# Stage one of the second half run inside stage three of the first, and the result written in place

## What was changed

While the back of pair i-1 of half one runs in step i of stage three, the same step now also does stage one for pair i-1 of half two, in seven slots: a centring of four matmuls, a square on ScalarE, a sum and an addition of epsilon on VectorE, a power of -1/2 on GpSimd, and the normalising write to `zs` on VectorE. The slots use two PSUM banks of their own (5 and 6); in half one the mix and the final product go through three banks each in place of four. x for these slots comes through one spaced buffer `xs`, in two parts. The final result overwrites the pair's x in one of three buffers, and is stored from there; `mb` has one half in place of two. Convolution tables, the square buffer and the parts of `zs` and x2 lie in other places, and the order of the table loads follows from that. Step loops of ScalarE and VectorE in stage three are unrolled. Stage one of half one and stage two are otherwise as before.

```diff
+YBUF = 3
+SPLIT = GRP * GRP * RPC
...
-MIX_BANKS = (2, 3, 4, 5)
-FIN_BANKS = (5, 0, 1, 4)
+MIX_BANKS = ((2, 3, 4), (2, 3, 4, 5))
+FIN_BANKS = ((0, 1, 4), (5, 0, 1, 4))
+ONE_BANKS = (5, 6)
...
-        xb = [sb(f"xb{k}", [P, XROW]) for k in range(2)]
-        mb = sb("mb", [P, 2, N])
+        xball = sb("xball", [P, YBUF * N])
+        xb = [xball[:, q * N:(q + 1) * N] for q in range(YBUF)]
+        mb = sb("mb", [P, N])
+        xs = sb("xs", [P, XROW])
+        xw = [xs[:, :], xball[:, YBUF * N - XROW:YBUF * N]]
+        tabs01 = sb("tabs01", [P, 2 * (LM + L3)])
+        in_mb = mb[:, 0:2 * (LM + L3)]
+        pairs_of_tables = [t[:, q * (LM + L3):(q + 1) * (LM + L3)] for t in (tabs01, in_mb) for q in range(2)]
+        sq = tabs01[:, LM + L3:LM + L3 + 1024].rearrange("p (k n) -> p k n", k=2)
...
+                if not h:
+                    for p in range(2, PAIRS):
+                        sp.wait_ge(cent_ready, (p - 1) * GROUPS)
+                        sp.dma_start(spaced(p % 2), spaced_rows(slice(p * P, (p + 1) * P))).then_inc(xw_in[p % 2], 16)
+
+                    sp.wait_ge(cent_ready, PAIRS * GROUPS)
+                else:
+
+                    sp.wait_ge(y_ready, h * PAIRS * GROUPS)
+                for j in range(2, TBUF):
                     load_taps3(j, j)
                     load_tapsm(j, j)
+                sp.wait_ge(ss_ready, (h + 1) * PAIRS * GROUPS)
+                load_taps3(1, 1)
+                load_tapsm(1, 1)
+                for i in range(YBUF):
+                    if h:
+                        sp.wait_ge(stored[i], h * len(range(i, PAIRS, YBUF)) * 16)
+                    load_x(i)
...
+                def store(i):
+                    row = first_row + i * P
+                    sp.wait_ge(fin_kept, (h * PAIRS + i + 1) * GROUPS)
+                    sp.dma_start(out_rows[row:row + P, :], xb[i % YBUF]).then_inc(stored[i % YBUF], 16)
+
+                def reload_x(i):
+                    sp.wait_ge(stored[i % YBUF], x_uses(h, i))
+                    load_x(i + YBUF)
+
+                def load_xs(p, part):
+
+                    at = slice(0, SPLIT) if part == 0 else slice(SPLIT, H)
+                    row = (PAIRS + p) * P
+                    if p:
+                        sp.wait_ge(cent_ready, (PAIRS + p - 1) * GROUPS + (GRP, GROUPS)[part])
+                    sp.dma_start(spaced(0)[:, at, :], spaced_rows(slice(row, row + P))[:, at, :]).then_inc(xs_in[part], 16)
+
+                if h + 1 < HALVES:
+
+                    sp.wait_ge(conv_ready, (h + 1) * C)
+                    sp.wait_ge(pads_ready, 1)
+                    load_xs(0, 0)
+                    load_xs(0, 1)
+                for i in range(PAIRS):
+                    if h + 1 < HALVES and i + 1 < PAIRS:
+                        load_xs(i + 1, 0)
+                    if h + 1 < HALVES or i + 1 < PAIRS:
+                        store(i)
+                    if h + 1 < HALVES and i + 1 < PAIRS:
+                        load_xs(i + 1, 1)
+                    if i + YBUF < PAIRS:
+                        reload_x(i)
...
+                def one_root(p, slot):
+
+                    n = p * GROUPS + slot
+                    pool.wait_ge(var1_ready, n + 1)
+                    nc.gpsimd.tensor_tensor(out=rstd1[:, n % 2, :], in0=var1[:, n % 2, :], in1=minus_half(2 * GRP),
+                                            op=ALU.pow).then_inc(rstd1_ready, 1)
...
+                if not h:
+                    for p in range(PAIRS):
+                        centre(p // 2, p % 2)
+                else:
+
                     pe.wait_ge(fin_kept, h * PAIRS * GROUPS)
-                centre(0, 0)
-                centre(0, 1)
-                with pe.Fori(1, PAIRS // 2) as it:
-                    for kk in range(2):
-                        centre(it, kk)
...
+                    def centre_next(slot):
+
+                        if h + 1 == HALVES or not back:
+                            return
+                        mo = (i - 1) * GROUPS + slot
+                        if slot == 0:
+                            pe.wait_ge(xs_in[0], i * 16)
+                        if slot == GRP - 1:
+
+                            pe.wait_ge(xs_in[1], i * 16)
+                        if mo >= 2:
+                            pe.wait_ge(z_ready, (PAIRS + i - 1) * GROUPS + slot - 1)
+                        for rr in range(GRP):
+                            mm = nc.tensor.matmul(ps[:, ONE_BANKS[mo % 2], rr * P:(rr + 1) * P],
+                                                  xs[:, (GRP * slot + rr) * P:(GRP * slot + rr + 1) * P], cent, start=True, stop=True)
+                        mm.then_inc(cent_ready, 1)
...
+                        if g in (1, 3, 5):
+                            centre_next(g // 2)
...
+                        centre_next(3)
...
+                    for g in range(1, GROUPS):
+                        if front:
                             y_transposes(g)
                             gram(g - 1)
+                        if g in (1, 3, 5):
+                            centre_next(4 + g // 2)
...
+                    def square_next(slot):
+
+                        if h + 1 == HALVES or not back:
+                            return
+                        mo = (i - 1) * GROUPS + slot
+                        m = PAIRS * GROUPS + mo
+                        act.wait_ge(cent_ready, m + 1)
+                        act.wait_ge(ss_ready, m - 1)
+                        nc.scalar.activation(sq[:, mo % 2, :], ps[:, ONE_BANKS[mo % 2], :], ACT.Square).then_inc(sq_ready, 1)
...
-                            if h or not isinstance(i, int) or i:
-                                act.wait_ge(gnstat, n)
-                            if h or not isinstance(i, int) or i >= 2:
-
-                                act.wait_ge(stored[kk], stores(h, q))
+                        if g == 0 and n:
+                            act.wait_ge(gnstat, n)
+                        if n:
+
+                            act.wait_ge(y_ready, (n - 1) * GROUPS + g + 1)
                         act.wait_ge(mix_ready, n * GROUPS + g + 1)
-                        bank = ps[:, MIX_BANKS[g % len(MIX_BANKS)], 0:PIX]
-                        nc.scalar.activation(mb[:, kk, g * PIX:(g + 1) * PIX], bank, ACT.Copy,
+                        bank = ps[:, mix_banks[g % len(mix_banks)], 0:PIX]
+                        nc.scalar.activation(mb[:, g * PIX:(g + 1) * PIX], bank, ACT.Copy,
...
+                    def sums_next(slot):
+
+                        if h + 1 == HALVES or not back:
+                            return
+                        mo = (i - 1) * GROUPS + slot
+                        m = PAIRS * GROUPS + mo
+                        dve.wait_ge(sq_ready, m + 1)
+                        v.tensor_reduce(var1[:, mo % 2, :], sq[:, mo % 2, :].rearrange("p (q c) -> p q c", c=C), AX_X,
+                                        ALU.add).then_inc(ss_ready, 1)
+                        dve.wait_ge(ss_ready, m + 1)
+                        v.tensor_scalar(var1[:, mo % 2, :], var1[:, mo % 2, :], C * EPS_LN, None,
+                                        ALU.add).then_inc(var1_ready, 1)
+
+                    def normalise_next(slot):
+                        if h + 1 == HALVES or not back:
+                            return
+                        mo = (i - 1) * GROUPS + slot
+                        dve.wait_ge(rstd1_ready, mo + 1)
+                        scale = rstd1[0:VALID, mo % 2, :].rearrange("p (r b) -> p r b", b=2)
+                        v.scalar_tensor_tensor(
+                            out=z_out(i - 1, slot),
+                            in0=ps[0:VALID, ONE_BANKS[mo % 2], :].rearrange("p (r b c) -> p r b c", r=GRP, b=2),
+                            scalar=pixmask[0:VALID], in1=scale.unsqueeze(3).to_broadcast([VALID, GRP, 2, C]),
+                            op0=ALU.mult, op1=ALU.mult).then_inc(z_ready, 1)
...
-                        v.tensor_scalar(mb[:, 1 - kk, f * PIX:(f + 1) * PIX], ps[:, FIN_BANKS[f % len(FIN_BANKS)], 0:PIX], cv[:, 0:1], None,
+                        v.tensor_scalar(xb[(i - 1) % YBUF][:, f * PIX:(f + 1) * PIX], ps[:, fin_banks[f % len(fin_banks)], 0:PIX], cv[:, 0:1], None,
                                         ALU.add).then_inc(fin_kept, 1)
 
 
@@ -1178,10 +1289,16 @@
                             skip(g)
                             if g in SQ_SLOT:
                                 mix_square(SQ_SLOT[g])
+                        if g in (2, 4, 6):
+                            sums_next(g // 2 - 1)
+                        if g in (3, 5):
+                            normalise_next(g // 2 - 1)
                     if back:
                         attention(7)
                     if front:
                         mix_square(SQ_V[-1])
+                    normalise_next(2)
+                    if front:
 
                         dve.wait_ge(squared_v, (n + 1) * len(SQ_V))
```

(134 more changed lines are left out.)

134 lines of the change are left out of this document (50 added, 84 removed).

## The computation

```python
# block 0: convolutions
mu = x.mean(axis=1, keepdims=True); var = x.var(axis=1, keepdims=True)
x1 = (x - mu) * rsqrt(var + 1e-5) * ln_g + ln_b            # over the 64 channels of a pixel
x2 = silu(dw_conv3x3(x1))
s = dw5(x2) + dw7_dilated2(x2) + dw1x9(x2) + dw7x1(x2)       # depthwise
s = s * sigmoid(x2.mean(axis=(2, 3)) @ w_gate.T)
m = group_norm(einsum('oc,bchw->bohw', w_mix, s), groups=8)
x = x + 0.1 * (s + alpha * silu(m))
# block 1: channel attention, 8 heads
q, k, v = split(std_weight(qkv_w) @ x + qkv_b)
attn = softmax(l2norm(q) @ l2norm(k).T * temperature)        # 8 x 8 per head, over all pixels
out = x + std_weight(proj_w) @ (attn @ v) + proj_b
```

## The kernel as it stood

| | us |
|---|---|
| median of 3 runs | 1401.66 |
| lowest and highest run | 1396.59, 1405.74 |
| the profiled execution | 1402.15 (span 1400.3) |
| PE busy | 1216.5 (87%) |
| PE weight loads busy | 721.5 (52%) |
| DVE busy | 946.4 (68%) |
| ACT busy | 585.6 (42%) |
| POOL busy | 23.3 (2%) |

### Profiler output for the unedited kernel

The page is one execution under the profiler, slowest core; times in us unless marked ns, Lnnn a source line. Parts: engine busy times, 40 slices in busy tenths (PEclk is TensorE's granted clock), DMA queues, the critical chain, the costliest instruction groups (busy, mean ns, idle before and its releaser), DMA issues.

```text
span 1400.3 us, 25746 instructions
## 1 busy us (share of the span) xinstructions
PE 1216.5 (87%) x8358; PEld 721.5 (52%) x8358; DVE 946.4 (68%) x1995; ACT 585.6 (42%) x1129; POOL 23.3 (2%) x46
## 2 busy tenths in 40 slices
PE   4555999999999899899767659999999998998896
PEld 4553444454444555566456524444444455565554
DVE  6889566666665377776677876666666645776775
ACT  2332333333333567676523323333333337675762
POOL 0000000000000000000000000000000000000000
PEclk9896999999999899999978989999999999999998
DMA  8863444444443022234377645444444410243222
GB/s 162 158 134 120 123 127 127 130 131 131 131 131 88 1 93 93 93 125 153 93 176 138 138 127 132 131 130 128 128 127 125 130 51 1 94 144 134 93 93 93
DMA packets 85514, 162.94 MB, mean 116 GB/s; under 512 B 8000, under 2 KB 73792, under 8 KB 81488
## 3 DMA queue, kind: packets, MB, share of 16 engines
q1 hardware_dynamic: 84384, 161.80, 41.8%
q10 hardware_dynamic: 1072, 0.35, 0.3%
HBM read 135.94 MB, written 26.18 MB: 116 GB/s over the span
## 4 chain that ended last, share of the span: by engine, by line
issue 75%; PE 10%; DVE 8%; DMA 3%; ACT 2%; SPq 1%; POOL 1%; DVEq 0%; POOLq 0%; ACTq 0%
PE ps L652 2%; PE ps L589 2%; PE ps L689 2%; DVE zs L992 2%; PE ps L699 2%; DMA y<-mb 1%; DVE sg L962 1%; DMA xb<-x 1%; PE ps L575 1%; SPq L348 1%; DVE mb L1166 1%; ACT sq L739 1%; POOL sm L454 0%; PE ps L482 0%; DVE xb L1214 0%
## 5 line engine op out<-in xcount | busy, mean ns | idle before, releaser
L770 ACT ACTIVATE zs<-ps 127x448 f32 (+1 forms) x128 | 120.7, 943 | 433.6 <-PE ps L527 433.6
L527 PE MATMUL ps<-mb,tm 128*128 128x432 f16 (+3 forms) x1344 | 252.9, 344 | 5.2 <-DVE mb L1046 3.5
L527 PE MATMUL ps<-mb 128*128 128x432 f16 (+3 forms) x1344 | 249.7, 342 | 0.0
L482 PE MATMUL ps<-k,xb 128*128 128x128 f32 x896 | 128.3, 312 | 85.5 <-DVE zs L992 46.5
L1042 DVE CAST mb<-mb 128x448 f16<-128x448 f32 x128 | 50.4, 394 | 213.9 <-ACT mb L764 213.8
L527 PEld LDWEIGHTS ps<-mb,tm 128*128 128x128 f16 x1344 | 127.1, 98 | 127.8 <-issue 21.2
L527 PEld LDWEIGHTS ps<-mb 128*128 128x128 f16 x1344 | 126.4, 98 | 120.0 <-issue 21.4
L482 PEld LDWEIGHTS ps<-k,xb 128*128 128x128 f32 x896 | 123.3, 225 | 90.8 <-DVE zs L992 67.8
L1024 DVE TENSOR_TENSOR mb<-zs,mb 128x448 f16<-128x448 f16 (+1 forms) x128 | 118.7, 927 | 21.1 <-DVE mb L1021 13.8
L589 PE MATMUL ps<-sg,mixT 128*128 128x448 f32 x224 | 110.7, 576 | 6.0 <-ACT sg L809 3.4
L1043 DVE TENSOR_REDUCE xsum<-mb 128x448 f32 (+1 forms) x128 | 115.3, 901 | 0.0
(11 more groups left out here) (140 smaller groups left out, 1341.2 us busy)
## 6 DMA issues: line engine op xcount, KB each, us to landing
xb<-x SPq DMA_DIRECT2D x32, 1568.0 KB, 9.5
tm<-tabm_dram SPq DMA_DIRECT2D x64, 448.0 KB, 3.7
mb<-tabm_dram SPq DMA_DIRECT2D x64, 448.0 KB, 3.8
y<-mb SPq DMA_DIRECT2D x15, 1568.0 KB, 9.4
t<-tab_dram SPq DMA_DIRECT2D x64, 168.0 KB
mb<-tab_dram SPq DMA_DIRECT2D x64, 168.0 KB
t<-tab_dram SPq DMA_DIRECT2D x64, 22.5 KB
mb<-tab_dram SPq DMA_DIRECT2D x64, 22.5 KB
```

The source lines that it names most:

```text
L482: mm = nc.tensor.matmul(ps[:, g, rr * P:(rr + 1) * P], xb[kk][:, (GRP * g + rr) * P:(GRP * g + rr + 1) * P], cent, start=True, stop=True)
L527: mm = nc.tensor.matmul(bank[:, cols(lo, hi)], tm[j][:, a, o:o + P], x2h[:, j % 2, b, cols(lo + d, hi + d)], start=(n_ == 0), stop=(n_ == ...
L770: nc.scalar.activation(channel(c)[0:VALID, :], ps[0:VALID, 2 + j % 2, 0:COLS], ACT.Copy).then_inc(conv_kept, 1)
```

## On the chip

Run time went down by 0.83%.

The changed kernel took 1389.43 us (median of 4 runs, 1387.96 to 1391.32), against 1403.7 us for the kernel before on the same chip (4 runs, 1396.59 to 1406.84). The ratio is 0.9917, with a 95% interval of 0.9893 to 0.994. It is faster by 14 us, 0.8%, and not by the 41 us that were forecast. That lies just outside the forecast range of 1335 to 1388, and in the outcome (within 1%) that had been given a chance of 0.09.

A forecast was written before the change was run, and what follows sets the result against it. Steps with slots were bounded by VectorE and TensorE, 30.7 us each, plus some 4 us idle. 1402 - 100 (stage one) + 60 (eight steps) - 3 (store wait) gave about 1359, with a stage-two loss 1361 us; range 1335 to 1388.

The forecast's parts named there:

- The removal of stage one, about 100 us, all on the path: Stage one of half two stands alone before the change, nothing else can run then; removing it takes off about 100 us.
- The work added to a step: VectorE to 30.7 us, TensorE to 30.7: Back steps of stage three, half one: stage one adds 11 us on VectorE and 6.52 on TensorE, 30.7 us each.
- A step of 35 us: some 4 us of idle time, 60 us over eight steps: Same steps: GpSimd trips, remaining attention chain and three banks leave 4 us idle; 27.5 us becomes 35, costing 60 over eight.
- the 7.5 us that the forecast gave for everything: Growth of each of the eight back steps of stage three, half one, from about 27.5 us to 35.
- 3 us back from the store wait: Stage three, both halves: the 1.7 us a step wait before the mix copy goes, mostly off the path; 3 us back.
- The other side: 40 us a step and 1402 us: Serial slots through two banks, each stall holding up other engines: eight steps cost 100 us; 1402, or 1410 with late stage two.

## Afterwards

### Why the prediction missed

**Main cause of the measured outcome.** The overlap itself won nothing. Stage one of half two, alone, is worth 99 us: the kernel before with small stores, in whose steps no store is waited for, takes 1386.3 us, and the changed kernel with that stage left out and four banks in half one takes 1287.1. Run inside stage three it costs 102 us (1389.4 - 1287.1). The two cancel, and the gain is the store wait. With the stores of the kernel before cut to a seventh, so that ScalarE no longer waits 1.4 us a step for a store that lands behind an x load, that kernel went from 1399.5 to 1386.3 us, 13 us, with the stages still apart. In the changed kernel the result lies in one of three x buffers, the copy into `mb` waits for no store, and the steps of half two take 27.1 us against 28.4; that this is the same effect is read from the missing wait, not isolated in that kernel. The sum, 13 + 99 - 102 = 10 us, comes out by construction, as its terms are differences between the same four times, so it proves nothing by itself; against the kernel before the gain was 14 us in the first comparison and 10 to 11 by its later runs (1399.5 and 1400.8). What supports the reading is where the time was won: up to the convolutions of half two 3 us, behind them, where nothing overlaps, 8.

**The removal of stage one, about 100 us, all on the path.** Right: 99 us by the two runs just named, though they differ in buffers too, so that this is no clean measurement of the stage alone.

**The work added to a step: VectorE to 30.7 us, TensorE to 30.7.** Right for VectorE, 30.6 us, with some luck: a step before had 20.7 us and not 19.7, and the slots added 9.9 and not 11. TensorE came to 33.5 us at a granted clock of 0.96; without the powers it did the same matmuls in 31.9 us at 1.00. That leaves 1.2 us of the miss, and the base explains it: a whole step before had 25.8 us of TensorE where the forecast had 24.2.

**A step of 35 us: some 4 us of idle time, 60 us over eight steps.** This is the step that failed. A steady step took 41.1 us, VectorE idle for 10.6 of them, from a base of 28.4 us where the forecast took 27.5, and the eight steps cost 102 us (by the traces 90 us in the seven steps that also have a front, and 12 between the last of them and stage three of half two). The mechanism, slots that fill one engine's idle time but lengthen a chain that runs from engine to engine, was named; its size was wrong. Two of the terms are known, both of which the forecast had lumped into those 4 us:
- The third PSUM bank for the mix and the final product. With stage one left out, three banks in half one took 1307.0 us and four took 1287.1: 20 us, 2.2 a step over six steps (29.6 against 27.4). With three, TensorE waited 1.65 us a step for VectorE's square to leave a bank, and its granted clock was 0.95 in place of 1.00. The forecast named the three banks, but gave them no price of their own. Inside the kernel with slots this price was not measured.
- The trips to GpSimd. With the powers left out of the slots the time fell from 1389.4 to 1360.8 us, 28.6 us, 3.75 in a steady step. A power of eight elements a partition takes 1.68 us on GpSimd, and VectorE waits in order behind it. The kernel before showed 0.55 and 0.70 us for powers of one and two elements; the forecast took no price for eight.

The remaining 54 us (1360.8 - 1307.0), 7.7 us in a steady step, are what the slots and their loads of x cost without those trips, about the 7.5 us that the forecast gave for everything.

**3 us back from the store wait.** Too small by 10: the wait was taken as mostly off the path. It was on it. In the kernel before, VectorE's square waited 1.2 us a step for ScalarE's late copy of the mix, a copy for the attention stood behind that square, and TensorE waited 0.8 us a step for it; with the small stores all three waits were gone. The 1.4 us of ScalarE's waiting cost 1.0 us of the step in each half (28.3 to 27.3 and 28.4 to 27.4).

**The other side: 40 us a step and 1402 us.** The step was even a little longer, 41.1 us, and the eight cost what this side had said, 102 against 100 us. The time stayed below because the store wait gave its 13 us. That the result came within 1.5 us of the forecast range is owed to this second miss, which hid part of the first.

**What stays open.** How the 54 us divide between engines. With three quarters of the centring matmuls taken out the time did not move (1391.2 us) while the granted clock in that stretch fell from 0.96 to 0.83, so either the slower clock ate the gain or these matmuls were not on the chain. Whether slots placed elsewhere in the step would cost less wasn't tried.

### What to carry to other kernels

When a stage is moved into the shadow of another, price the chain that runs through the host's step and the guest's, and not only the busy time of the fullest engine. Here TensorE was already busy for 25.8 of 28.3 us, the work of both stages came to 31.9 us of TensorE and 30.6 of VectorE, and the step took 41.1. Price what the guest takes besides work: a PSUM bank given up (20 us here, measured without the guest's work) and a hop to a slow engine in the middle of an in-order stream (29 us). And when a change that does several things gets faster, run the smallest of them alone. Here relieving one store wait of 1.4 us a step, with no overlap, was worth 13 us, as much as the whole change.

### What the runs showed of the hardware

Less work for TensorE did not make it finish sooner. With 953 matmul records in place of 1122 in four steps it was busy for 133.5 us in place of 134.0, at a granted clock of 0.83 in place of 0.96; full speed is the 2.4 GHz level. In the changed kernel, after TensorE had waited 2.15 us, the granted clock was 0.52 for 3.1 us, which is the 1.2 GHz level, and then 1.00 again; a group of four transposes took 1.05 us in the slow piece and 0.60 behind it. So such a stretch is a mixture of the two levels. The Trainium skill, page "TensorE: Matmul & The Clock Gate", section "HAM oscillation — how this bites in real kernels", says of a bf16 kernel that short idle spells between groups of matmuls made the clock swing between its two rates. The trace agrees, with 1.00 where TensorE was 94% busy (102.2 of 108.5 us) and 0.83 where it was 80% busy (133.5 of 167.4). But it was 0.96 at 82% (134.0 of 164.4), so the busy share alone doesn't tell the clock. That the lower clock came from the freed time, and not from something else in that run, is read from these rows and was not isolated.

The time of GpSimd's power grows with the number of elements a partition: 0.555 us for one, 0.698 for two, 1.682 for eight, that is 0.16 us for each further element between one and eight. The Trainium skill, page "GPSIMD Engine Reference", section "3.1 Elementwise — side-by-side cycle accounting", gives about 2.6 cycles an element for a two-input tensor_tensor at 1.2 GHz; its example is an addition, and for the power the measured rows decide: 0.16 us would be, by estimate, about 190 of those cycles an element.

The order in which one engine issues two transfers mattered by 52 us. A store issued ahead of the next x load landed after 6.2 us in place of 9.4. But the load was issued 3.3 us later in the step, since SyncE first waited for what the store needs, and took 9.3 us to land in place of 7.5. It came 2.8 us late in each of the four steps read, and TensorE's granted clock in that stretch was 0.92 where it had been 1.00.
